# Neighborhood attention on one core: ScalarE's copy of the turned rest probabilities moved ahead of two exponentials

### What is the reference?

```python
qkv = (x @ w_qkv + b_qkv).reshape(B, H, W, 3, NH, HD)
q, k, v = qkv[..., 0, :, :] * SCALE, qkv[..., 1, :, :], qkv[..., 2, :, :]
...
attn = jnp.einsum('bhwnd,bhpwqnd->bnhwpq', q, k_nb)
attn = attn + bias.transpose(0, 1, 3, 2, 4)[None]
attn = jax.nn.softmax(attn.reshape(B, NH, H, W, K * K), axis=-1)
out = jnp.einsum('bnhwpq,bhpwqnd->bhwnd', attn, v_nb).reshape(B, H, W, C)
return out @ w_proj + b_proj
```

### What was edited?

On ScalarE, the copy of the turned rest probabilities of strip n - 1 is put ahead of the exponentials of heads 2 and 3 of group 1 of strip n. Before, it came behind them. No other instruction changes its place on its engine.

```diff
                             if 1 <= n <= STRIPS:
                                 main_out(n - 1)
+                            if 1 <= n <= STRIPS:
+                                rest(n - 1)
                             if n < STRIPS:
                                 exponential(n, 1, range(NH // 2, NH))
-                            if 1 <= n <= STRIPS:
-                                rest(n - 1)
                             if n >= 3:
                                 strip_out(n - 3)
```

### What did one profiled run look like?

The page is one execution under the profiler, slowest core; times in us unless marked ns, Lnnn a source line. Parts: engine busy times, 40 slices in busy tenths (PEclk is TensorE's granted clock), DMA queues, the critical chain, the costliest instruction groups (busy, mean ns, idle before and its releaser), DMA issues. The chain is left out here.

```text
span 440.8 us, 17345 instructions
## 1 busy us (share of the span) xinstructions
PE 394.8 (90%) x6743; PEld 322.9 (73%) x6743; DVE 287.0 (65%) x1298; ACT 285.8 (65%) x693; POOL 167.9 (38%) x274
## 2 busy tenths in 40 slices
PE   4899996799999999997668999999999559889996
PEld 2666665588888888886536978887878544389996
DVE  1743225489999999996645677767777758701334
ACT  2646556578888888886356767676766127567664
POOL 9593804345554554552002524252524036300000
PEclk9999998899999999998959999999999859989999
DMA  8976557557566575664000010101010154000324
GB/s 224 259 192 176 183 184 189 148 120 165 123 155 154 124 167 130 147 152 115 14 1 2 25 48 24 48 24 50 24 48 25 49 198 207 0 0 1 143 96 144
DMA packets 81094, 47.13 MB, mean 107 GB/s; under 512 B 22096, under 2 KB 76816, under 8 KB 80800
## 3 DMA queue, kind: packets, MB, share of 16 engines
q1 hardware_dynamic: 77952, 45.44, 37.2%
q0 software_dynamic: 1408, 0.71, 1.0%
q10 hardware_dynamic: 1696, 0.53, 0.6%
HBM read 29.34 MB, written 17.08 MB: 105 GB/s over the span
## 5 line engine op out<-in xcount | busy, mean ns | idle before, releaser
L876 ACT ACTIVATE probs<-probs,negmax 128x140 f32<-128x140 f32 x256 | 84.1, 400 | 24.9 <-DVE negmax L815 24.9
L815 DVE CUSTOM_DVE_ANT_0 probs<-ps_s,bias_tab 128x140 f32<-128x140 f32 x256 | 59.6, 298 | 5.2 <-PE ps_s L747 5.2
L1005 POOL TENSOR_SCALAR expo<-expo 128x512 f32<-128x512 f32 x15 | 22.3, 1487 | 75.6 <-ACT relu L1117 75.6
L643 POOL COPY probs_rest<-probs 128x80 f32<-128x80 f32 x64 | 16.2, 253 | 70.8 <-ACT probs L876 70.2
L747 PE MATMUL ps_s<-k_now,q_now 32*32 32x140 f32 x2048 | 37.0, 295 | 3.6 <-issue 2.1
L1503 DVE TENSOR_TENSOR res<-ps_a,chunked 128x256 f32<-128x256 f32 x32 | 13.6, 425 | 37.4 <-PE ps_a L1390 37.4
L770 PE MATMUL ps_o<-v_main,main_t 124*32 124x33 f32 x2048 | 31.6, 196 | 5.3 <-issue 5.3
L1384 PE MATMUL ps_r<-z_t,wn_t 128*128 (+1 forms) x176 | 35.3, 283 | 0.9 <-ACT wn_t L1449 0.9
L718 PE MATMUL ps_key<-ident,probs 128*124 128x128 f32 x256 | 35.5, 285 | 0.0
L770 PEld LDWEIGHTS ps_o<-v_main,main_t 124*32 124x32 f32 x2048 | 31.3, 111 | 5.5 <-issue 5.5
L823 DVE COPY main_t<-ps_key 124x512 f32<-124x512 f32 x32 | 22.1, 691 | 17.7 <-PE ps_key L718 16.1
(11 more groups left out here) (175 smaller groups left out, 1076.8 us busy)
## 6 DMA issues: line engine op xcount, KB each, us to landing
v_main<-v_windows SPq DMA_DIRECT2D x32, 528.0 KB
v_windows<-v_tok SPq DMA_DIRECT2D x32, 132.0 KB
res<-in_x SPq DMA_DIRECT2D x16, 256.0 KB, 5.4
t_map<-res SPq DMA_DIRECT2D x16, 256.0 KB, 2.3
chunked<-t_map SPq DMA_DIRECT2D x2, 2048.0 KB, 9.7
out<-res SPq DMA_DIRECT2D x7, 512.0 KB, 2.7
v_windows<-v_tok SPq DMA_DIRECT2D x32, 99.0 KB
v_rest<-v_windows SPq DMA_DIRECT2D x128, 16.5 KB
```

The lines of the kernel that those rows point to most:

```text
L815: nc.vector.tensor_tensor_reduce(out=probs[:, n % 2, g, h, :], in0=ps_s[h][:, g * KEYS:(g + 1) * KEYS], in1=bias_tab[:, rows, g, h, :], sc ...
L876: last = nc.scalar.activation(probs[:, n % 2, g, h, :], probs[:, n % 2, g, h, :], ACT.Exp, bias=negmax[:, n % 2, g, h:h + 1], scale=-1.0)
L1005: nc.gpsimd.tensor_scalar(expo[:, s, 0, :], expo[:, s, 0, :], 1.0, None, ALU.min)\
```

### What were the times without the change?

| | |
|---|---|
| time, median of 3 runs | 440.76 us (439.94 to 441.25) |
| profiled execution, its own time | 443.08 us |
| its span | 440.8 us |
| TensorE matmuls busy | 394.8 us (90%) |
| TensorE weight loads busy | 322.9 us (73%) |
| VectorE busy | 287.0 us (65%) |
| ScalarE busy | 285.8 us (65%) |
| GpSimd busy | 167.9 us (38%) |
| mean granted TensorE clock | 0.955 of full speed |
| attention exponentials, line 876 | 256, 84.1 us in all, 400 ns each |

### What happened to the run time?

Faster: a run takes 0.75% less time than it did.

The changed kernel takes 437.19 us (median of 6 runs, 436.54 to 438.45) beside 440.56 us for the kernel before on the same chip (median of 6, 439.94 to 441.37). The ratio is 0.9925 with a 95% interval of 0.9910 to 0.9941: 3.4 us faster, between 2.6 and 4.0.

The account below looks back on a forecast made before the run. TensorE was taken to set the attention loop's pace, interrupted in every second strip. Saving 0.18 us a pair over about 13 pairs, 2.3 us, gave 440.76 - 2.3 = 438.5 us, range 437.5 to 440.3.

Parts of the forecast that it names:

- the copy ends the long strips: Attention loop: ScalarE's rest copy holds TensorE's weighing in every second strip; moved, it should end some 0.6 us earlier.
- The slack of the exponentials: ScalarE, attention: the two exponentials end about 0.37 us later, still more than 1.3 us before the transposes that read them.
- GpSimd's gathering: Attention: the exponentials' other reader, claimed to be no closer to its consumer after the change; no size given.
- VectorE comes next: Attention strips: VectorE, busy about 3.9 us of a 4.22 us strip, allows 4.13 us but little less.
- The way to a slower result: Later exponentials and shifted GpSimd copies push VectorE or last strips, 0.1 us in 30 strips: near 443 us; slower 0.04.
- one term: Attention loop: long strips shrink from 4.31 to 4.13 us, 0.18 us a pair, about 13 pairs, 2.3 us.
- The cross-check: TensorE's idle time ahead of line 764, 90 to 196 us: eleven waits, 1.9 us in all, said to agree with 2.3.

### Why was the prediction right in its mechanism and too small in its size?

**The main cause.** The change gained because a wait went away. In the kernel before, TensorE's weighing step waited in every second strip for ScalarE's copy of the turned rest probabilities, which stood behind two exponentials (a weighing that waits like this is called held here, one that doesn't free). TensorE's matmuls in the kernel before, the scores at line 747 and the start of the weighing at line 764:

```profile
160.34 0.43 PE L764 MATMUL ps_o<-v_rest,rest_t 80*32 80x132 f32 x8 [0.16 <-issue]
...
163.39 1.12 PE L747 MATMUL ps_s<-k_now,q_now 32*32 32x140 f32 x64
164.45 0.43 PE L764 MATMUL ps_o<-v_rest,rest_t 80*32 80x132 f32 x8
...
167.51 1.12 PE L747 MATMUL ps_s<-k_now,q_now 32*32 32x140 f32 x64
168.78 0.43 PE L764 MATMUL ps_o<-v_rest,rest_t 80*32 80x132 f32 x8 [0.16 <-issue]
```

From the end of a strip's scores at 164.51, VectorE's bias and ScalarE's row of work up to the end of that copy at 168.58 took 4.07 us, and the weighing's first loads began 0.17 us later, at 4.24. TensorE needs 4.20 us from the first loads of a held weighing (160.31) to the end of the next scores (164.51). The two together made a pair of strips of 8.44 us, while TensorE alone would take two times 4.11. With the move the copy ends 3.45 us after the scores instead of 4.07, the weighing begins at 4.04, and the pair fell to 2 x 4.108 = 8.22 us. Over 21 strips in the middle of the attention that is 88.79 us before and 86.27 after, and from the first to the last rest copy 137.08 and 134.07: 3.0 us in this pair of profiles, where the medians differ by 3.4 with an interval of 2.6 to 4.0.

**What held.** The direction, and the cause: the copy ends the long strips. Three orders show it. With the copy between the two exponentials the strip was 4.109 us, the same as with the full move (4.107 on the same chip), so between these two positions it doesn't matter how early the copy ends, only that it ends ahead of TensorE's arrival. The times alone (438.12 and 437.87 us beside 440.48) could not have told this from a loss of half the gain. With the exponentials put off further, behind both copies, it was 4.108 us and the kernel took 437.29 us beside 441.50. With the copy of the turned output (0.37 us) put ahead of the exponentials and the rest copy, in the order of before, the kernel took 446.41 us beside 441.50, TensorE's idle time ahead of the weighing grew from 1.9 to 4.3 us in the same stretch, and the pair from 8.44 to 8.71.

**The slack of the exponentials**, the time from their end to the transposes that read them, was forecast at over 1.3 us and was 1.3 us. With the output copy moved ahead of them too, 1.0 us was left and nothing was lost; GpSimd's gathering, which also reads them, cost nothing either.

**That VectorE comes next** was read as a limit that would allow 4.13 us a strip but little less. That floor did not follow from the prediction's own figure, 3.9 us of VectorE work in a strip. The strip became 4.108 us with VectorE busy 81.21 of 84 us and TensorE's matmuls recorded as busy all 84.00. TensorE's own work is the first limit; VectorE has about 3% left. The way to a slower result has a slip as well: 0.1 us in each of 30 strips on top of 440.76 us is 443.8, not 443.

**What failed: the size of one term.** The prediction took the short strip for the undisturbed one and let only the long strips shrink, to 4.13 us: 4.31 - 4.13 = 0.18 us for a pair, times 13 pairs, 2.3 us. That gave 438.5 us and a range from 437.5, above the 437.19 measured. Both strips shrank, to 4.11 us: the long one lost 0.20 us and the short one 0.02. The term was therefore about 0.23 us, as the loss of 88.79 - 86.27 = 2.52 us over a stretch with eleven held strips shows. The short strip of 4.13 began with a held weighing, and a held weighing also runs a little longer: from its first loads to the first loads of the transposes behind it are 1.35 us (160.31 to 161.66), in a free one 1.33 (164.44 to 165.77).

Times the same 13 pairs the term gives 3.0 us, and so 437.8 us, which lies inside the range. So the term explains 0.7 of the 1.3 us by which the forecast was too high. Another 0.2 us is the kernel before, whose median was 440.56 us beside the changed kernel and not the 440.76 that the sum started from. The last 0.4 us is not traced to anything and is within the interval.

**The cross-check misled.** The prediction checked its sum against TensorE's idle time ahead of the weighing, eleven waits of 1.9 us in all, and these seemed to confirm it. But nearly all of them show 0.16 us where the pair loses 0.23, since idle time is counted from the modelled end of the scores to the start of the held matmuls (168.63 to 168.78). In a strip that isn't held, those matmuls start at 164.45, while the scores' last one is recorded until 164.51. From the start of the scores the held weighing comes at 1.27 us and the free one at 1.06, so the held strip loses 0.21 us at this place, not 0.16; the 0.02 us by which the held weighing itself is longer is not idle time at all. Nor is every held weighing among the eleven: the one at 118.09 us, 0.13 us behind the scores, is missing. In the Trainium skill, "Perfetto Trace Analysis", section Per-instruction lifecycle, the end of a TensorE instruction is given as an estimate from its size, and this trace agrees with its overlap of 0.06 us. By the same section of the Trainium skill a result becomes visible to other engines only after the end that is recorded for a ScalarE instruction; here 0.17 us lie between the copy's end at 168.58 and the loads that wait for it at 168.75.

**What stays open.** Of the 3.4 us, 3.0 are read in the attention of the two profiles, and the rest lies within the interval. Of those 3.0, 2.5 lie in the 21 regular strips, and only there is the cause shown. The other 0.5 belong to the first nine copies and the last two intervals, where single waits of TensorE of about 2 to 3 us move about from run to run: the first nine copies spanned 37.85 us before, and 37.64, 37.35, 38.54, 38.21 and 37.37 in the five profiles of kernels whose strip is 4.11 us. The granted clock differs there too, between 0.70 and 0.87 from 70 to 90 us over the same six profiles. What the change did there, and how much the clock did, can't be told.

### What carries over to other kernels?

When strips alternate between two lengths, look for two chains that hand over to each other. Here the pair was their sum, 4.24 + 4.20 us, and with the copy out of the way it came down to twice what TensorE needs by itself. Size the gain by the whole repeating unit, here the distance of the same instruction over a whole number of pairs of strips, and not by the difference of two neighbours or by the idle time shown. A copy that another engine waits for only has to be early enough: 0.30 us ahead of the weighing did as well here as 0.59. What it was moved ahead of cost nothing while its own reader was still 1.0 us away; less than that was not tried.

### What did the runs show of the hardware that was not expected?

- The idle time that the profile shows ahead of a held TensorE step is less than what the step costs: 0.16 us shown, 0.23 us lost per pair of strips. A free step's first load and matmul start together (165.99 and 165.99), in a held one the matmul follows its load by 0.03 us (168.75 and 168.78).
- A ScalarE instruction in a row of them delays the next by less than its recorded time: 0.37 us recorded, 0.27 us from its start to the next start; two exponentials of 0.70 us recorded put the copy behind them 0.61 us later (167.60 to 168.21).
- A weight load row with 0.22 us of "issue" ahead of it is no sign of a hold: it stands ahead of the undisturbed weighings too (164.44 us before, 161.88, 165.99 and 170.09 after). The held ones shown read 0.42, and 0.63 with the output copy in front; one that read 0.27 there was just held, its loads 0.19 us behind the end of the copy.
